# A two-layer relational graph network on one core: the first tile's order, late self-loop products, and the tile at which scatters begin

**Trace summary.** One profiled execution on the slowest core, in us unless ns is written; L12 is line 12 of the kernel. 1 busy time (PEld: TensorE's weight loads), 2 busy tenths in 40 slices (PEclk: granted clock), 3 DMA queues, 4 the chain that ended last, 5 costly groups with the idle time before them and its releaser, 6 DMA issues.

```text
span 2312.3 us, 50013 instructions
## 1 busy us (share of the span) xinstructions
PE 2247.1 (97%) x13524; PEld 2003.9 (87%) x13524; DVE 1946.1 (84%) x5819; ACT 1107.8 (48%) x2664; POOL 1275.6 (55%) x996
## 2 busy tenths in 40 slices
PE   6998999999999979999999999999999999999997
PEld 5886888888888868888888888889999999999997
DVE  6786888888888877777777777779999999999999
ACT  4332333333333322222222222237888888888886
POOL 3223555544444434444444444436888888888887
PEclk9999999999999989999999999999999999999999
DMA  9997877777643334444444445446888877877874
GB/s 348 388 400 218 226 217 221 224 220 218 170 127 88 74 78 91 91 91 90 90 90 91 91 91 145 91 95 232 280 275 282 280 275 280 284 275 278 288 274 161
DMA packets 187649, 452.42 MB, mean 196 GB/s; under 512 B 23864, under 2 KB 95320, under 8 KB 187560
## 3 DMA queue, kind: packets, MB, share of 16 engines
q1 hardware_dynamic: 134568, 396.21, 48.3%
q0 software_dynamic: 50272, 52.68, 16.8%
q10 hardware_dynamic: 2720, 2.62, 0.3%
HBM read 259.02 MB, written 192.42 MB: 195 GB/s over the span
## 4 chain that ended last, share of the span: by engine, by line
PE 31%; DVE 24%; issue 8%; DMA 1%; DVEq 0%; ACT 0%; POOLq 0%; SPq 0%; ACTq 0%
PE psM L629 29%; DVE cst L1211 6%; DVE dst_row L1185 6%; DVE psM L1176 5%; DVE dst_row L1194 3%; DVE psS L1220 2%; PE psT L579 1%; DVE loB L912 1%; DVE loA L912 1%; DVE cnr L1202 1%; PE psS L592 1%; DMA agg<-magg,sidx 1%; PE psS L590 0%; DVE cnr L1205 0%; DMA xg<-agg,src_i 0%
## 5 line engine op out<-in xcount | busy, mean ns | idle before, releaser
L1015 DVE SCALAR_TENSOR_TENSOR xg<-psM,cw,xg 128x256 f32<-128x256 f32 x1568 | 682.0, 477 | 150.2 <-PE psM L629 149.8
L629 PE MATMUL psM<-basis_hi,hiA 128*128 128x512 f32 x1960 | 784.0, 400 | 15.6 <-DVE loA L912 15.6
L629 PE MATMUL psM<-basis_hi,loA 128*128 128x512 f32 x1960 | 766.5, 391 | 0.0
L629 PE MATMUL psM<-basis_lo,hiA 128*128 128x512 f32 x1960 | 765.0, 390 | 0.0
L498 POOL DMA_INDIRECT agg<-magg,sidx x136 | 217.0, 1596 | 524.8 <-ACT magg L795 472.1
L629 PEld LDWEIGHTS psM<-basis_hi,hiA 128*128 128x128 f32 x1960 | 369.6, 189 | 86.7 <-issue 12.1
L629 PEld LDWEIGHTS psM<-basis_hi,loA 128*128 128x128 f32 x1960 | 369.1, 188 | 79.5
L629 PEld LDWEIGHTS psM<-basis_lo,hiA 128*128 128x128 f32 x1960 | 370.3, 189 | 71.3
L764 ACT ACTIVATE xg<-psM,cw 128x256 f32<-128x256 f32 x392 | 164.6, 472 | 439.0 <-PE psM L629 434.6
L556 POOL TENSOR_TENSOR xg<-dst_row,xg 128x512 f32<-128x512 f32 x194 | 251.9, 1298 | 126.1 <-DVE dst_row L1194 126.0
L783 ACT ACTIVATE hiA<-psT 128x256 fp32r<-128x256 f32 x196 | 75.3, 384 | 446.6 <-PE psT L579 446.6
(11 more groups left out here) (102 smaller groups left out, 4408.3 us busy)
## 6 DMA issues: line engine op xcount, KB each, us to landing
xg<-in_x_dram SPq DMA_DIRECT2D x196, 512.0 KB, 5.5
agg<-agg_init SPq DMA_DIRECT2D x194, 512.0 KB
basis_raw<-agg SPq DMA_DIRECT2D x98, 512.0 KB, 6.5
dst_row<-agg SPq DMA_DIRECT2D x98, 512.0 KB, 4.1
out_dram<-xg SPq DMA_DIRECT2D x97, 512.0 KB, 4.8
pre_e<-xg SPq DMA_DIRECT2D x98, 128.0 KB, 4.4
xg<-pre_e SPq DMA_DIRECT2D x98, 128.0 KB, 3.1
dst_row<-in_dst_dram SPq DMA_DIRECT2D x10, 625.0 KB, 12.3
```

What stands on the lines that cost most here:

```text
L629: last = pe.matmul(psM[b][:], h[:, k % 2, kh * P:(kh + 1) * P], w[:, kh, b * W2:(b + 1) * W2], start=(n == 0), stop=(n == 3 * KH - 1))
L1015: dve.scalar_tensor_tensor(out=acc[:, s, j], in0=psM[b][:, j * D:(j + 1) * D], scalar=cw[:, s, n + 2:n + 3], in1=acc[:, s, j], op0=ALU.mul ...
```

**Starting point.**

| | us |
|---|---|
| median of 3 runs | 2306.82 (2305.41 to 2308.77) |
| profiled execution, its own time | 2314.38 |
| its span | 2312.3 |
| TensorE busy | 2247.1 (97%) |
| VectorE busy | 1946.1 (84%) |
| ScalarE busy | 1107.8 (48%) |
| GpSimd busy | 1275.6 (55%) |
| six `loop_w1` products of a tile, start of the first to start of what follows | 0.71 (803.97 to 804.68) |
| TensorE busy in 180 to 220 us | 29.77 of 40 |
| TensorE busy in 800 to 840 us | 25.27 of 40 |
| DMA engines' busy share in 100 to 180 us | 1.02 to 1.03 |

**Task.**

```python
h = relu(layernorm(x)); h_init = h
td = maximum(current_time - edge_weight, 0); td = td / (td.max() + 1e-8)
enorm = exp(-0.1 * td)                       # one factor for each edge
for basis, comp, loop_w, bias in (layer 1, layer 2):
    coef = comp[edge_type]                   # E x 10
    msg = sum(coef[:, b] * (h[src] @ basis[b]) for b in range(10)) * enorm
    h = relu(segment_sum(msg, dst, N) + bias + h @ loop_w)
out = x + layernorm(h + h_init) * ln_g + ln_b
```

**Change tried.** Five things are done. The order at the start is new: ages, statistics and the hi and lo parts of tile 0 stand ahead of most basis splits, three of the five basis pairs are loaded from the sync queue, and the largest age is found by a TensorE transpose instead of GpSimd's all-reduce, with identity products (`keep_warm`) around it. The targets of the first three tiles are turned by TensorE instead of being read from the broadcast list `dst_row`. The scatters of layer 1 begin at tile 22 instead of 20. The `loop_w1` products of the last eight tiles of layer 1 move behind the last tile, with rows kept aside for them and results in other buffers. There, 24 identity products precede layer 2, and the split of `loop_w2` moves into layer 2.

```diff
-    LAG = 20
+    LAG = 22
+    WARM = 11, 4, 3
+    ND = 8
+    WARM_TURN = 24
+    LATE_HEAD = 3
...
+        def late(l, t):
+            return l == 0 and isinstance(t, int) and ET - ND <= t < ET
+        def pre_bank(t):
+            return psM[1] if late(0, t) and t % 2 == 1 else psT[1]
...
         def _(sp):
             load_list(etime, edge_time, s_time)
             sp.dma_start(ctime[:, :], flat(current_time).to_broadcast([P, 1])).then_inc(s_time, 16)
+            load_basis1(sp, 2)
             load_list(type_i, edge_type, s_type)
...
+            load_basis1(sp, 3)
             load_weights(0, loop_w1)
             load_list(dst_i, dst, s_dst)
+            load_basis1(sp, 4)
             load_stat_x(0, 0)
...
             for i in range(TE):
-                sp.wait_ge(e[0]["pe"][i], 16 * len(range(i, ET, TE)))
+                sp.wait_ge(e[0]["pe"][i], 16 * len(range(i, ET - ND, TE)))
...
+            for t in range(ET - ND, ET):
+                sp.wait_ge(e[0]["pre"], t + 1)
+                sp.dma_start(tile_rows(t), late_pre(t)).then_inc(s_late, 16)
...
         def _(pool):
-            pool.wait_ge(s_td, 3)
-            pool.partition_all_reduce(tmax[:, 1:2], tmax[:, 0:1], P, RMAX).then_inc(s_tmax, 1)
...
         def _(pe):
+            def keep_warm(n):
+                for _ in range(n):
+                    pe.matmul(psT[1][:, 0:P], ident[:], ident[:], start=True, stop=True, skip_group_check=True)
+            keep_warm(WARM[0])
+            pe.wait_ge(s_td, 3)
+            pe.matmul(psS[0:1, 0:P], tmax[:, 0:1], ident[:], start=True, stop=True, is_transpose=True).then_inc(s_tmax, 1)
+            keep_warm(WARM[1])
+            def turn_targets():
+                pe.wait_ge(s_list, 1)
+                pe.wait_ge(s_td, 5)
+                for t in range(3):
+                    last = pe.matmul(psS[:, t * P:(t + 1) * P], dst_f[:, t:t + 1].to_broadcast([P, P]), ident[:],
+                                     start=True, stop=True, is_transpose=True, skip_group_check=True)
+                last.then_inc(s_turn, 1)
...
                 if l == 1:
                     pe.wait_ge(e[0]["magg"], ET)
-                    pe.wait_ge(e[0]["pre"], ET)
+                    for _ in range(WARM_TURN):
+                        pe.matmul(psS[:, 0:P], ident[:], ident[:], start=True, stop=True, skip_group_check=True)
...
                             if b == 2:
-                                if l == 0 and ran(t, ET):
+                                if l == 0 and ran(t, ET) and not late(l, t):
                                     loop_product(t, k % 2)
+                                if l == 0 and isinstance(t, int) and t == ET:
+                                    for i in range(LATE_HEAD):
+                                        loop_product(ET - ND + i, i % 2)
...
+                if l == 0:
+                    for i in range(LATE_HEAD, ND):
+                        loop_product(ET - ND + i, i % 2)
...
         def _(act):
-            for b in range(NBK):
-                for kh in range(KH):
-                    act.dma_start(basis_raw[:, kh, b * W2:(b + 1) * W2], ...
+            for b in range(2):
+                load_basis1(act, b)
...
                     norm_e(0)
+                    hi_e(0)
+                    act.wait_ge(s_basis_raw[2], 32)
+                    split_basis(0, 2)
                     split_loop(0)
                     std_e(1)
-                    act.wait_ge(s_basis_raw[2], 32)
-                    split_basis(0, 2)
+                    act.wait_ge(s_basis_raw[3], 32)
+                    split_basis(0, 3)
                     norm_e(1)
-                    hi_e(0)
...
                     for b in range(NBK):
                         split_basis(1, b)
+                        if LATE_HEAD + b < ND:
+                            keep_pre(ET - ND + LATE_HEAD + b)
...
+                    if l == 0 and t == ET:
+                        for i in range(2):
+                            keep_pre(ET - ND + i)
                     if t > 0 and not (l == 1 and t == ET):
                         hi_msg(t - 1)
...
-                    if l == 0 and t == 4:
+                    if l == 1 and t == 1:
+                        act.wait_ge(e[0]["wm"], ET)
                         split_loop(1)
...
         def _(dve):
                 if l == 0:
+                    split_basis(0, 0)
                     age_edges()
                     measure_e(0, 0, 0)
                     aggregate_e(0)
-                    split_basis(0, 0)
                     rstd_e(0)
                     nmr_e(0)
+                    split_basis(0, 1)
+                    largest_age()
+                    lo_e(0, 0)
+                    scale_ages()
                     measure_e(1, 1, 0)
                     aggregate_e(1)
+                    split_basis(0, 2)
                     split_loop(0)
-                    split_basis(0, 1)
                     rstd_e(1)
                     nmr_e(1)
-                    scale_ages()
-                    split_basis(0, 2)
-                    lo_e(0, 0)
                     split_basis(0, 3)
-                    split_basis(0, 4)
                     list_edges()
...
-                            if l == 0 and isinstance(t, int) and t == 1:
-                                dve.wait_ge(s_dst_row, 16 * ROW_PARTS)
...
+                        if l == 0 and isinstance(t, int) and t == 3:
+                            dve.wait_ge(s_dst_row, 16 * ROW_PARTS)
```

More of the change, by code:

```diff
@@ L137, in rgcn_kernel, with rows_hi, rows_lo, hi_rows @@
         pe_t = xg[:, 7].rearrange("p (s d) -> p s d", s=TE)
+        def rows_hi(l, t):
+            i = t - (ET - ND) if isinstance(t, int) else -1
+            if l == 1 or i < 0 or i >= ND - 2:
+                return None
+            return [hiA[:, i % 2, D:W2], hiB[:, i % 2, D:W2], loop_hi[:, 1, i % 2, :]][i // 2]
+        def rows_lo(l, t):
+            i = t - (ET - ND) if isinstance(t, int) else -1
+            if l == 1 or i < 0 or i >= ND - 2:
+                return None
+            return [loA[:, i % 2, D:W2], loB[:, i % 2, D:W2], loop_lo[:, 1, i % 2, :]][i // 2]
+        def hi_rows(l, t, s):
+            own = rows_hi(l, t)
+            return hiA[:, s, 0:D] if own is None else own
+        def lo_rows(l, t, s):
+            own = rows_lo(l, t)
+            return loA[:, s, 0:D] if own is None else own
+        def late(l, t):
+            return l == 0 and isinstance(t, int) and ET - ND <= t < ET
+        def pre_bank(t):
+            return psM[1] if late(0, t) and t % 2 == 1 else psT[1]
+        def late_pre(t):
+            i = t - (ET - ND)
+            return xg[:, 2 + i // 4, i % 4 * D:(i % 4 + 1) * D]
         magg20 = basis_raw[:, :, :].rearrange("p k n -> p (k n)").rearrange("p (s d) -> p s d", s=MR)
@@ L163, in rgcn_kernel @@
         cnr = sb("cnr", [P, 2, 2, 2])
+        ones = sb("ones", [1, P])
+        third = sb("third", [P, P])
+        s_turn = sem("s_turn")
+        s_third = sem("s_third")
         psT = [ctx.enter_context(nc.psum_tensor(f"psT{i}", [P, W2], F32)) for i in range(2)]
@@ L172, in rgcn_kernel @@
         s_dve_go = sem("s_dve_go")
+        s_late = sem("s_late")
         s_src = sem("s_src")
@@ L278, in flat, with load_basis1 @@
             return v.rearrange("(a n) -> a n", a=1)
+        def load_basis1(eng, b):
+            for kh in range(KH):
+                eng.dma_start(basis_raw[:, kh, b * W2:(b + 1) * W2],
+                              basis1[b * 2:b * 2 + 2, kh * P:(kh + 1) * P, :].rearrange("b p n -> p b n")
+                              ).then_inc(s_basis_raw[b], 16)
         @block.sync
@@ L365, in _ @@
                     load_stat_x(0, t // 2 + 1)
-                if t > 0:
+                if 0 < t <= ET - ND:
                     sp.wait_ge(e[0]["pre"], t)
@@ L369, in _ @@
             assert done1 == NG and done2 == NG
-            sp.wait_ge(e[0]["pre"], ET)
-            sp.dma_start(tile_rows(ET - 1), pe_t[:, (ET - 1) % TE]).then_inc(e[0]["pe"][(ET - 1) % TE], 16)
             for i in range(TE):
-                sp.wait_ge(e[0]["pe"][i], 16 * len(range(i, ET, TE)))
+                sp.wait_ge(e[0]["pe"][i], 16 * len(range(i, ET - ND, TE)))
             def load_pre(t):
@@ L397, in _ @@
                     load_stat_x(1, t // 2 + 1)
+                if t + TE == ET - 20:
+                    sp.wait_ge(s_late, 16 * ND)
                 if t + TE < ET:
@@ L460, in _ @@
             pool.memset(eps[:], LN_EPS).then_inc(s_const, 1)
+            pool.memset(ones[:], 1.0).then_inc(s_const, 1)
             pool.memset(zero_row[:], 0.0).then_inc(s_fill, 1)
@@ L566, in _, with spread_age @@
         def _(pe):
-            pe.wait_ge(s_const, 3)
+            def keep_warm(n):
+                for _ in range(n):
+                    pe.matmul(psT[1][:, 0:P], ident[:], ident[:], start=True, stop=True, skip_group_check=True)
+            pe.wait_ge(s_const, 4)
+            keep_warm(WARM[0])
```

(132 more changed lines are left out.)

**Forecast.** TensorE was taken to set the pace of both edge layers, with gains from its idle time and work leaving full tiles. Terms -10.2 - 2 - 5.7 - 1.8 + 0.3 - 1.5 = -20.9 gave about 2286 us, range 2279 to 2295.

**After the run.** The edit hardly moved the run time (-0.42%).

| | before | after |
|---|---|---|
| median, us | 2308.77 (2305.41 to 2312.22, 7 runs) | 2299.51 (2297.6 to 2300.3, 7 runs) |
| ratio | | 0.9958, 95% interval 0.9947 to 0.9968 |
| profiled execution, its own time | 2314.38 | 2299.51 |
| its span | 2312.3 | 2297.7 |

The kernel is 9.3 us faster by the medians. The two traces differ by 14.6 us: the profiled execution of before stood 5.6 us above the median of its own kernel, that of after on it.

The account below looks back on a forecast made before the run.

Parts of the forecast that it names:

- The scatters from tile 22 on: First scatters of layer 1: two more gathers pass first, so TensorE's stall goes, -10.2 us, and slow products after it, -2.
- The start: First tiles: tile 0 about 3 us forward, tile 1 about 3.7, mostly lost to VectorE's longer x-load wait; -1.5 us counted.
- strongest way to lose: Sync-queue basis loads delay starting sums, first-scatter stall returns two tiles on, copies and identity products delay layer 2's transposes; about 2312 us.
- The self-loop products: Between the layers: eight products of 0.71 us leave full tiles and fill TensorE's idle time there, -5.7 us.
- the two copies: Between the layers, on ScalarE: two copies now stand ahead of the last message, +0.3 us.
- The clock between the layers: Layer 2's first products: TensorE kept busy, so they take 0.40 us, not 0.63; nine lose about 0.2 each, -1.8 us.

**Why the prediction was wrong: one wait taken from an unusually long execution, and a start that lost time.**

The prediction was 2286 us, 20.9 below the 2306.82 of the three runs known then, range 2279 to 2295. The kernel measured 2299.51, 9.3 below the 2308.77 of seven. The direction was right, the size less than half. The main cause is a stall that was priced from one execution, at 12.2 us where the medians give 4.3: 7.9 of the 11.6 us missed. The second is a start that turned from a gain into a loss, some 3 us more. A tile is placed below by the start of the transpose of its rows on TensorE.

**The scatters from tile 22 on: -12.2 said, -4.3 measured.** The step read TensorE's 10.2 us stall in the trace of before, added 2 for slow products behind it, and took the sum as what every execution pays. The mechanism is right: with only the start of the scatters moved to tile 22 the stall is gone, and the kernel before took 2303.24 us for 2307.53 (3.0 to 7.4 us less by the interval). But a second trace of the unchanged kernel lost 3.2 us there, not 12.1. In both, GpSimd issued the gather that was waited for at 201.2 to 201.7 us; VectorE could use its row 9.4 us later in one and 2.75 us later in the other. There was a sign ahead of any run: the profiled execution took 2314.38 us, and the runs of the same kernel 2305.41 to 2308.77. A trace 7.6 us above its median has 7.6 us somewhere that the median doesn't have, and a single long wait on a DMA is the first place to look. All 34 other timed runs of that kernel lie below it, but nine took over 2311 us; these have no trace, so whether the same wait makes them long is not shown. With the scatters from tile 22 on none of ten runs was above 2305.17. Putting the scatters back to tile 20 in the changed kernel cost 4.2 us by the medians, though its own profiled execution lost 10.8 there.

**The start: -1.5 said, about +1.6 by the traces.** The step said that tile 0 comes about 3 us earlier, that VectorE then waits for an x load bound by the DMA engines, and that the transfers come no earlier. The first two hold: TensorE's first product starts 6.7 us earlier and VectorE's wait grew from 5.23 us to 10.48. The third was too kind: the transfers came later. Three of the five basis pairs, two loads each, went to the sync queue. Its issues follow one another there, so the broadcast list behind them was issued 2.4 us later, the first starting sum 2.6 and the x load landed 2.7 us later than in the first trace of before. TensorE then stood 8.1 us, where the two traces of before show 2.9 and 4.2, and the next tile went slowly behind it (9.9 us for 8.0, at a mean granted clock of 0.80). With the basis loads put back on ScalarE's queue the kernel took 2294.75 us, 4.8 faster. So that move alone costs more than the rest of the new start gives, which is 3.3 us at tile 8 against the second trace of before and 0.15 against the first; the rest was not taken apart. With the loads back, the DMA engines also moved 6.27 MB and not 5.29 in the first 20 us; at the 412 GB/s that the changed kernel's DMA moves from 25 to 30 us the difference is worth 2.4 us (an estimate), and how much of the loss is this and how much the place in the queue is not shown. The sizes at the start hang on the trace as well: tile 8 stands at 87.10, 90.26 and 90.13 us in three traces with the old start and at 91.82, 90.82 and 91.76 in three with the new one, a loss of 0.6 to 4.7 us. The prediction named these loads as its strongest way to lose, but tied them to the stall at the scatters, and gave no time to the x load. The first scatter did start later, at 202.79 us where three traces with the old start show 199.0 to 199.8, but no tile waited for it.

The Trainium skill, "DMA: Bandwidth & Descriptors", section "Issuing engines are not separate DMA queues", says that transfers started from different engines share the same 16 DMA engines, and that starting them from several engines saves only the time to issue them, usually small beside the transfer. The trace shows that time: the six loads on the sync queue took 0.94, 1.12 and 0.90 us of its issue time, pair by pair. Here those 3 us stood ahead of a chain that is waited for, and the move cost 4.8 in the end.

Part of the early first product was lost sooner. Tile 1's rows are transposed 7.8 us earlier than in the second trace of before, tile 2's only 2.8: TensorE idles 2.74 us on tile 1's lo part, since VectorE still has lo parts of the basis, targets and edge weights to make, and itself waits 1.92 us for the targets that TensorE turns only at 21.62 us. TensorE's granted clock then falls to a mean of 0.67 in 25 to 30 us.

**The self-loop products: -5.7 and +0.3 said, -5.9 measured.** Seven tiles shorten by 0.75 us, from 8.02 to 7.27, and layer 2's first transpose stands 0.65 us further forward. This step held; the 0.3 for the two copies was not measured by itself.

**The clock between the layers: -1.8 said, -1.7 measured, in part by luck.** The step said that the late self-loop products and 24 identity products keep layer 2's first products at 0.40 us. From layer 2's first transpose to its third the changed kernel needs 12.99 us, the second trace of before 14.65. Without the identity products TensorE idled 6.17 us, its first products took 0.63 us, and the next transpose came 3.0 us later. The Trainium skill, "TensorE: Matmul & The Clock Gate", section "What's actually happening", calls the throttled clock the default, which activity lifts; the traces agree, with 0.63 us at a granted clock of 0.50 (1.2 GHz) after the idle stretch and 0.40 at 1.00 (2.4 GHz) after the identity products. They are no guarantee: in two of the four traces with these 24 products, the one with the x load issued earlier and the one with the scatters back at tile 20, TensorE idled 0.74 and 0.73 us behind them, no longer than in the other two, and products behind still took 0.63 us. Both lost the 1.6 us again.

**Sum by the traces** (after against the second trace of before): start +1.6, first scatters -3.2, products -5.9, clock -1.7, which is -9.2 at the last tile of layer 2; the node stage gives back 1.2, to -8.0. It took 769.2 to 770.0 us in the five traces with the change and 768.0 to 768.6 in the three without; why is open. The medians give -9.3, and the second trace's own time, 2307.62 us, is 1.1 below the median of before.

**The room behind the x wait is not free either.** With the x load issued ahead of the starting sums, tile 8 came 8.25 us earlier, and the kernel took 2299.96 us, no less. GpSimd waits for all starting sums before its first scatter, and that came at 203.29 us where the changed kernel has 202.79. While GpSimd then catches up with two scatters on each even tile, VectorE waits 20 times for a gathered row, and 6.9 us are given back by tile 65. That the scatters ahead make these rows late is read from the waits; no run tested it alone.

**What to carry to other kernels.**

Before a wait is priced from a profile, set the profiled execution's own time beside the median, and take a second trace where it stands higher: a single wait on a DMA can be 12 us in one execution and 3 in the next. When work is moved forward into a stretch where the DMA engines are full, count what stands in which queue; the issue time of a few loads is paid by all that is behind them, some 3 us here. And look for the next limit before a wait is counted as gain: here a tile that came earlier met the scatters.

**What the runs showed of the hardware.**

- One gather of 128 rows, issued right behind a first accumulating scatter within 0.6 us of the same time in two executions, was used 2.75 and 9.4 us after its issue, each time after a wait for it.
- TensorE's clock after a short idle was not the same each time. Four traces have 24 identity products and then 0.73 to 0.84 us of idle: in two the next products ran at 0.40 us, in one at 0.63 from the first on, in one at 0.63 from the fifth on.
- Where TensorE stood 3.4, 4.2, 4.7, 6.2 and 8.1 us behind the x load, the tile after it took 9.3 to 10.4 us at a mean granted clock of 0.76 to 0.86; where it stood 1.1 and 2.9 us, 8.0 us at 1.00.
